# A state-space block: C products two units at a time, TensorE's order changed, softplus summed by TensorE

### Which function is being tuned?

```python
xn = layernorm(x) * (1 + scale) + shift
x_in, z = split(xn @ in_proj_w.T)
u = silu(causal_conv(x_in))
dt_r, B, C = split(u @ x_proj_w.T)
dt = softplus(dt_r @ dt_proj_w.T + dt_proj_b)
h = h * exp(dt * A) + (dt * u) * B        # along the sequence
y = sum_n(h * C) + u * D
out = x + gate * ((y * silu(z)) @ out_proj_w.T)
```

### What does the change do?

- GpSimd multiplies two units in one instruction (2048 elements), four a step instead of eight; both are released together, when both have been scanned. `make_xdt` moves to the start of the next step and is followed by `mark_starts` after the first `last_input_term`.
- VectorE no longer makes dt. ScalarE makes relu(x) into `dtx` besides log(1 + exp(-|x|)) in `sp`; TensorE sums both through the identity (`dt_sum`, four f32 products of 256 columns) into the bank of the projection; ScalarE copies the sum back (`copy_dt`).
- VectorE's `gate_y` stands after the second scan of a step instead of before it.
- TensorE's list is in another order: the sums stand in pairs, those of the last pair of a step (6, 7) after the z projections of the next one, and those of units 4 and 5 at the end of a step, behind `rows_of_out`, `dt_sum` and, by step, `transposes`, `x_proj` (m = 1) or `spread_b` (m = 3).

```diff
+            def dt_sum(g, par, m):
+                need(pe, s_l, NP * g + m + 1)
+                for a in (0, 1):
+                    half = ps_dt[:, a * T:(a + 1) * T]
+                    nc.tensor.matmul(half, ident[:, :], dtx[:, 0, a * T:(a + 1) * T], start=True, stop=False)
+                    last = nc.tensor.matmul(half, ident[:, :], sp[:, a * T:(a + 1) * T], start=False, stop=True)
+                last.then_inc(s_dtsum, 1)
...
             def step(g, par, m):
                 item(g, par, m, 0, in_proj_z, 0)
-                item(g, par, m, 0, skip, 0)
-                item(g, par, m, 0, sum_states, 0)
                 item(g, par, m, 0, in_proj_z, 1)
-                item(g, par, m, 0, sum_states, 1)
+                for i in (6, 7):
+                    item(g, par, m, -1, sum_states, i)
                 if not opens(g, m):
                     item(g, par, m, 6, convolve)
                 item(g, par, m, 7, in_proj_x, 0)
-                item(g, par, m, 0, sum_states, 2)
                 item(g, par, m, 7, in_proj_x, 1)
+                item(g, par, m, 0, skip, 0)
+                for i in (0, 1):
+                    item(g, par, m, 0, sum_states, i)
...
                 item(g, par, m, 2, dt_proj)
                 if exists(g - 1):
                     out_proj(g - 1, 1 - par, m)
-                item(g, par, m, 0, sum_states, 3)
+                for i in (2, 3):
+                    item(g, par, m, 0, sum_states, i)
                 item(g, par, m, 0, skip, 1)
...
+                if exists(g - 1):
+                    rows_of_out(g - 1, 1 - par, m)
+                item(g, par, m, 2, dt_sum)
+                if m == 0 and exists(g + 2):
+                    transposes(g + 2, 0)
+                if m == 1 and exists(g + 1):
+                    x_proj(g + 1, 1 - par, 0)
+                    x_proj(g + 1, 1 - par, 1)
                 if m == 3 and exists(g + 1):
                     spread_b(g + 1, 1 - par, 0)
-                item(g, par, m, 0, sum_states, 5)
...
+                    spread_b(g + 1, 1 - par, 1)
...
+                for i in (4, 5):
+                    item(g, par, m, 0, sum_states, i)
                 if m == 0 and exists(g + 2):
                     transposes(g + 2, 1)
...
-                need(act, s_dt, M)
+                need(act, s_dts, 32 * M)
+                nc.scalar.activation(dtx[:, 0, :], ps_dt, ACT.Relu)
                 nc.scalar.activation(sp[:, :], ps_dt, ACT.Abs).then_inc(s_abs, 1)
...
+            def copy_dt(g, par, m):
+                need(act, s_dtsum, NP * g + m + 1)
+                nc.scalar.activation(dtx[:, 0, :], ps_dt, ACT.Copy).then_inc(s_dt, 1)
...
                     copy_result(g - 1, 1 - par, m)
+                item(g, par, m, 2, copy_dt)
                 item(g, par, m, 1, decays, 0, 2)
...
-            def make_dt(g, par, m):
-                M = NP * g + m
-                need(dve, s_dts, 32 * M)
-                need(dve, s_l, M + 1)
-                v.scalar_tensor_tensor(out=dtx[:, 0, :], in0=ps_dt, scalar=0.0, in1=sp[:, :],
-                                       op0=ALU.max, op1=ALU.add).then_inc(s_dt, 1)
...
                     item(g, par, m, 0, input_terms, k, 1)
+                    item(g, par, m, 0, scan_unit, k, 1)
+                    item(g, par, m, 0, input_terms, k, 2)
                     if k == 0:
                         item(g, par, m, -1, gate_y)
-                    item(g, par, m, 0, scan_unit, k, 1)
-                    item(g, par, m, 0, input_terms, k, 2)
-                    if k == 1 and not opens(g, m):
-                        item(g, par, m, 2, make_dt)
                     item(g, par, m, 0, scan_third, k, 0)
...
-                hb = h[:, i % NH, :, :]
+                two = h[:, n:n + 2, :, :]
...
-                need(pool, s_scan, unit + 1)
-                nc.gpsimd.tensor_tensor(hb, hb, c_bc[:, par, n, :][:, None, :].to_broadcast([P, NB, T]),
-                                        ALU.mult).then_inc(s_hc, 1)
+                need(pool, s_scan, unit + 2)
+                nc.gpsimd.tensor_tensor(two, two, c_bc[:, par, n:n + 2, :][:, :, None, :].to_broadcast([P, 2, NB, T]),
+                                        ALU.mult).then_inc(s_hc, 2)
...
             def step(g, par, m):
-                item(g, par, m, 1, wait_xdt)
-                item(g, par, m, -1, weight_states, 7)
+                item(g, par, m, -1, weight_states, 6)
+                if not opens(g, m):
+                    item(g, par, m, 1, make_xdt)
+                    item(g, par, m, 1, wait_xdt)
+                item(g, par, m, 0, last_input_term, 0)
                 if not opens(g, m):
                     item(g, par, m, 1, mark_starts)
-                item(g, par, m, 0, last_input_term, 0)
                 item(g, par, m, 0, weight_states, 0)
-                item(g, par, m, 0, weight_states, 1)
                 item(g, par, m, 0, third_input_term)
-                for i in (2, 3):
-                    item(g, par, m, 0, weight_states, i)
+                item(g, par, m, 0, weight_states, 2)
                 item(g, par, m, 0, last_input_term, 1)
-                for i in (4, 5):
-                    item(g, par, m, 0, weight_states, i)
-                item(g, par, m, 2, make_xdt)
-                if not closes(g, m):
-                    item(g, par, m, 0, weight_states, 6)
+                item(g, par, m, 0, weight_states, 4)
```

More of the change, by code:

```diff
@@ L216, in mamba_block @@
         s_l = sem("softplus_log")
+        s_dtsum = sem("softplus_parts_summed")
         s_dt = sem("dt_ready")
@@ L668, in step @@
                     out_proj(g - 1, 1 - par, m)
-                item(g, par, m, 0, sum_states, 3)
+                for i in (2, 3):
+                    item(g, par, m, 0, sum_states, i)
                 item(g, par, m, 0, skip, 1)
[L671 to L675, removed]
+                if exists(g - 1):
[6 more added lines that the diff above has]
+                    x_proj(g + 1, 1 - par, 1)
                 if m == 3 and exists(g + 1):
                     spread_b(g + 1, 1 - par, 0)
-                item(g, par, m, 0, sum_states, 5)
[L679 to L690, removed]
                     spread_b(g + 1, 1 - par, 1)
                 if closes(g, m):
-                    last_out_begun(3)
-                item(g, par, m, 0, sum_states, 7)
+                    for piece in range(NP):
+                        last_out_begun(piece)
+                for i in (4, 5):
+                    item(g, par, m, 0, sum_states, i)
                 if m == 0 and exists(g + 2):
@@ L722, in fill @@
                 spread_b(0, 0, 1)
+                dt_sum(0, 0, 0)
                 whole_in(1, 1, 1)
@@ L726, in fill @@
                 dt_proj(0, 0, 1)
+                dt_sum(0, 0, 1)
             def drain():
+                for i in (6, 7):
+                    sum_states(G - 1, 1, NP - 1, i)
                 for m in range(NP):
@@ L962, in opening @@
                 last_decays(0, 0, 0, 1)
+                copy_dt(0, 0, 2)
                 rstd_of(2)
@@ L993, in fill @@
                 softplus(0, 0, 0)
+                copy_dt(0, 0, 0)
                 conv_input(1, 1, 1)
@@ L999, in fill @@
                 softplus(0, 0, 1)
+                copy_dt(0, 0, 1)
                 mean_of(2)
@@ L1150, in step @@
                     item(g, par, m, 0, scan_last, k, 1)
-                if opens(g, m):
-                    make_dt(0, 0, 2)
             def drain():
@@ L1175, in drain @@
                                     ALU.add).then_inc(s_res, 1)
-            make_dt(0, 0, 0)
-            make_dt(0, 0, 1)
             over_groups(dve, step)
@@ L1185, in weight_states @@
             def weight_states(g, par, m, i):
-                k, n = divmod(i, QN)
+                n = i % QN
                 unit = 2 * QN * (NP * g + m) + i
-                hb = h[:, i % NH, :, :]
+                two = h[:, n:n + 2, :, :]
                 if m == 0 and i == 0:
                     need(pool, s_cl, 16 * (g + 1))
-                need(pool, s_scan, unit + 1)
-                nc.gpsimd.tensor_tensor(hb, hb, c_bc[:, par, n, :][:, None, :].to_broadcast([P, NB, T]),
-                                        ALU.mult).then_inc(s_hc, 1)
+                need(pool, s_scan, unit + 2)
+                nc.gpsimd.tensor_tensor(two, two, c_bc[:, par, n:n + 2, :][:, :, None, :].to_broadcast([P, 2, NB, T]),
+                                        ALU.mult).then_inc(s_hc, 2)
             def last_input_term(g, par, m, k):
```

### What does the profiler show before the change?

How to read it: one execution, slowest core, us unless ns; L and a number is a source line. 1 busy time by engine, 2 the same in 40 slices (tenths; PEclk the granted TensorE clock), 3 DMA queues, 4 the chain that set the end, 5 groups by cost and what they waited for, 6 DMA issues and landing times.

```text
span 3517.1 us, 63452 instructions
## 1 busy us (share of the span) xinstructions
PE 2977.8 (85%) x19444; PEld 1912.8 (54%) x19444; DVE 3356.7 (95%) x2589; ACT 2913.9 (83%) x6446; POOL 3304.7 (94%) x1667
## 2 busy tenths in 40 slices
PE   8688888888888888888888888888888888888877
PEld 4355555555555555555555555555555555555544
DVE  0899999999999999999999999999999999999998
ACT  4788888888888888888888888888888888878775
POOL 0899999999999999999999999999999999999997
PEclk9889999999999998999999999999999999999888
DMA  8655565555565556555556556556556555555532
GB/s 250 202 166 167 175 187 159 178 172 174 173 178 170 175 167 181 169 175 176 172 167 183 165 175 181 164 168 180 170 172 181 173 167 174 177 155 173 158 118 72
DMA packets 279756, 601.45 MB, mean 171 GB/s; under 512 B 29089, under 2 KB 96033, under 8 KB 279426
## 3 DMA queue, kind: packets, MB, share of 16 engines
q1 hardware_dynamic: 279426, 597.34, 56.7%
HBM read 477.96 MB, written 119.28 MB: 170 GB/s over the span
## 4 chain that ended last, share of the span: by engine, by line
POOL 42%; issue 38%; DVE 13%; PE 2%; ACT 2%; POOLq 1%; DMA 1%; SPq 0%; DVEq 0%; ACTq 0%
POOL h L1192 27%; POOL dbu L1201 7%; DVE h L1062 5%; POOL dtx L1217 4%; POOL dbu_third L1210 4%; DVE ps_dbu L1043 3%; DVE h L1093 2%; DVE h L1081 2%; ACT dec L844 1%; POOLq L250 1%; DVE h L1078 1%; PE ps_zo L571 0%; DMA xsh<-xs_rows 0%; DMA xs_rows<-xs 0%; POOL dtx L1226 0%
## 5 line engine op out<-in xcount | busy, mean ns | idle before, releaser
L1192 POOL TENSOR_TENSOR h<-h,c_bc 128x1024 f32<-128x1024 f32 x1022 | 2402.7, 2360 | 93.0 <-DVE h L1062 77.9
L844 ACT ACTIVATE dec<-rep,a_neg 128x256 f32<-128x256 f32 x2816 | 1193.1, 495 | 213.7 <-DVE h L1062 210.6
L1062 DVE TENSOR_TENSOR_SCAN h<-dec,ps_dbu 128x1024 f32<-128x1024 f32 x512 | 1169.3, 2284 | 14.6 <-ACT dec L844 1.3
L559 PE MATMUL ps_sum<-h,fold 128*32 128x256 f32 x8192 | 687.3, 409 | 482.4 <-POOL h L1192 477.8
L1043 DVE TENSOR_TENSOR ps_dbu<-rep,ps_b 128x1024 f32<-128x1024 f32 (+1 forms) x768 | 875.0, 1139 | 26.5
L873 ACT ACTIVATE ps_dbu<-rep,a_neg 128x256 f32<-128x256 f32 x1024 | 446.1, 468 | 241.4 <-DVE h L1081 209.5
L559 PEld LDWEIGHTS ps_sum<-h,fold 128*32 128x32 f32 x8192 | 164.9, 110 | 867.7 <-POOL h L1192 747.4
L539 PE MATMUL ps_zo<-xz,w_in 128*128 128x256 f32 x2048 | 634.6, 464 | 1.7 <-issue 1.5
L1201 POOL TENSOR_TENSOR dbu<-rep,b_bc 128x1024 f32<-128x1024 f32 x256 | 604.6, 2362 | 0.0
L1093 DVE TENSOR_TENSOR_SCAN h<-ps_dbu,dbu 128x512 f32<-128x512 f32 x512 | 593.6, 1201 | 3.4 <-ACT ps_dbu L873 2.9
L539 PEld LDWEIGHTS ps_zo<-xz,w_in 128*128 128x128 f32 x2048 | 453.4, 233 | 185.8 <-issue 114.7
(11 more groups left out here) (130 smaller groups left out, 2618.1 us busy)
## 6 DMA issues: line engine op xcount, KB each, us to landing
rep<-dtx_rows SPq DMA_DIRECT2D x512, 512.0 KB, 4.6
dtx_rows<-dtx SPq DMA_DIRECT2D x256, 256.0 KB, 4.9
xs_rows<-xs SPq DMA_DIRECT2D x128, 262.0 KB, 2.3
xsh<-xs_rows SPq DMA_DIRECT2D x128, 262.0 KB, 3.5
xsh<-xs_rows SPq DMA_DIRECT2D x128, 261.5 KB, 4.3
xsh<-xs_rows SPq DMA_DIRECT2D x128, 261.0 KB, 5.1
xsh<-xs_rows SPq DMA_DIRECT2D x128, 260.5 KB, 5.8
x_ln<-x SPq DMA_DIRECT2D x32, 512.0 KB, 6.7
```

What stands on the lines that cost most here:

```text
L559: last = nc.tensor.matmul(ps_y[j * CB:(j + 1) * CB, a * T:(a + 1) * T], fold[:, :], h[:, i % NH, j, :], start=False, stop=(n == QN - 1))
L844: last = nc.scalar.activation(dec[:, n, j, :], rep[:, k, 0, j, :], ACT.Exp, scale=a_neg[:, 2 * m + k, j, n:n + 1])
L1062: v.tensor_tensor_scan(h[:, n, :, :].rearrange("p c t -> p (c t)"), dec[:, n, :, :].rearrange("p c t -> p (c t)"), ps_dbu[:, :], 0.0, ALU. ...
L1192: nc.gpsimd.tensor_tensor(hb, hb, c_bc[:, par, n, :][:, None, :].to_broadcast([P, NB, T]), ALU.mult).then_inc(s_hc, 1)
```

### What were the times without the change?

| | |
|---|---|
| time, median of 3 | 3519.07 us (3517.42 to 3520.11) |
| the profiled execution, its span | 3518.98 us, 3517.1 us |
| busy: VectorE, GpSimd | 95%, 94% |
| busy: TensorE, ScalarE | 85%, 83% |
| mean granted TensorE clock | 0.932 |
| C product of one unit (L1192, GpSimd) | 2360 ns x1022 |
| `make_dt` (L1029, VectorE) | 683 ns x128 |
| Abs of softplus (L831, ScalarE) | 593 ns x128 |

### What did the forecast say?

VectorE bounds the kernel at 26.45 us a step, but a loop through ScalarE and TensorE was to come last: groups of 108.1 against 105.8 us, 2.3 x 31 = 72 us more, 3590 us (3480 to 3660); slower 0.71.

### Did it help?

Change in run time: +6.8%.

The changed kernel takes 3756.01 us against 3518.24 us, a ratio of 1.0678 (95% interval 1.0661 to 1.0695): 237 us slower. The direction was forecast, the size was not: 72 us were forecast, and the time lies above the range of 3480 to 3660 us.

The account below looks back on a forecast made before the run.

Parts of the forecast that it names:

- The saving of make_dt: VectorE's step loses the 0.68 us make_dt, about 0.6 in starts; if nothing else came last, 128 steps save 77 us.
- The rival in the prediction: TensorE reaches x_proj earlier or VectorE absorbs its lag; 0.6 us less about 0.3 for ScalarE, near 3465 us; faster 0.24.
- The loop through x_proj: At m = 1, VectorE's scans, ScalarE's list, rows_of_out, dt_sum, x_proj and unit 4's sum: 28.95 us until the next first scan.
- The failing step: At m = 0 and 2, ScalarE's list, longer by the Relu, holds back the last scan; the step stays near 26.2 us.
- the term of 8.9 us: ScalarE's decays wait for VectorE's third scan, 8.9 us after the step's first scan began; first term of the 28.95 us.
- 0.6 us for spread_b: At m = 3, spread_b (estimated 1.6 us) on TensorE makes the loop 26.8 us.
- hold back the last scan: At m = 0 and 2, ScalarE's list, about 0.55 us longer by the Relu, delays VectorE's last scan; step near 26.2 us.

Follow-up runs that it names:

- all three sums freed: The changed kernel with transposes and x_proj (with z projections of m = 2) moved, and out_proj split around the sums of units 2 and 3: 3554.9 us, ratio 1.0102.

### Why was the prediction right in direction and a third of the size?

**The main cause.** The changed kernel is 237 us slower because VectorE waits 270.7 us for sums that TensorE does late, where it waited 10.5 us before, against 62.9 us of work that VectorE lost. A further 29.4 us are stops at the start of every second group whose cause the profile doesn't show. The sums are late because TensorE does its list in order, and the new order puts long or blocked work ahead of them: transposes that wait for ScalarE (107.9 us of waits), `dt_sum` with `x_proj` (84.8 us), and dt_proj with out_proj (78.0 us). Moving the transposes alone behind the z projections took 83 us off. Moving x_proj behind the sums of units 4 and 5, with the z projections of m = 2 behind those of units 6 and 7, took 98 us off, and all of these moves together 176 us.

**The saving of make_dt: about right, and outweighed.** The prediction gave 77 us for make_dt if nothing else came last. VectorE's busy time fell by 62.9 us, but its idle time grew by 298.2 us. The rival in the prediction took 0.3 us a step back for ScalarE and called that 3465 us; 0.3 us in 128 steps is 38 us, so its own numbers give about 3480.

**The loop through x_proj: right to about 1%.** The prediction added up, from the third scan, ScalarE's list to the output gate (12.75 us), rows_of_out, dt_sum, x_proj and one sum, and VectorE's way from its first scan to the third: 28.95 us. In the trace after, the decays behind that scan start at 1851.29 us at m = 1 and at 1879.94 us one step on: 28.65 us. The gate took 12.56 us, rows_of_out 1.0, dt_sum 1.7, x_proj 3.6. VectorE's waits at this place, 2.70 us in the group shown and 84.8 us over the run, are close to what 28.95 us against steps of 26.2 makes them: 2.75 us a group, and the 84.8 us are 30 waits of about 2.7 and one of 4.5.

**The failing step: only one block ahead of one sum was followed.** "At m = 0 and 2 ... the step stays near 26.2" took for granted that the other sums come in time. In the sum for m = 1 the same step is the term of 8.9 us from the first scan to the third, which gives `gate_y`, between the two, no wait. Measured, the steps from m = 0 to 3 take 27.15, 32.11, 26.57 and 26.89 us, and m = 1 is 3.2 us over the 28.95: from its first scan (1838.94) to the decays behind the third (1851.29) it is 12.35 us and not 8.9. The difference is a block that the prediction never mentions, though the diff shows its place: the second half of the transposes stands at the end of m = 0's list. Before, it stood behind all eight sums; now the sums of units 6 and 7 come after it. It waits for ScalarE's modulate, the norm's scale and shift of the first half, which ends at 1841.7 us where TensorE is free at 1838.0, and `gate_y` waits 3.37 us for it all. TensorE's waits for modulate rose from 11.4 us over the run to 113.5. This one term is 107.9 us of VectorE's waits (7.4 of them once, at the end, where the kernel before has 7.9), more than the whole forecast. That it is the place in TensorE's list is what the move of the transposes shows: those waits fell to 7.3 us and the time by 83. ScalarE's longer list has a smaller part: without Relu and copy 91.5 of the 107.9 us stay.

At m = 3 the prediction had 0.6 us for spread_b, 19 us over the run, as a delay of the sum behind it. The trace after has 0.5 us of waits for spread_b, and the 29.4 us at every second group, where spread_b was done 2.65 us before VectorE went on (551.18 and 553.83 us); what holds VectorE there stays open.

**A second miss: the third scan.** The prediction had ScalarE's list, longer by the Relu, hold back the last scan by about 0.35 us a step; after, that is 7.6 us over the whole run. The third scan of a step's second half, which comes before it, is held instead, by 78.0 us, for the sum of unit 2; once the transposes and x_proj were moved and that sum stood between the halves of out_proj, the waits of the last scan rose to 37.3 us. So a wait of the predicted kind was there, hidden behind the other. make_dt stood right ahead of that third scan: without it VectorE comes there 0.6 us sooner, and waits 0.6 to 0.9 us in three of the four steps shown. With make_dt back and no dt_sum the waits are 9.1 us; how much of this is make_dt and how much dt_sum was not divided. In the step m = 3 TensorE idles 2.34 us for GpSimd's pair and 1.04 us for silu_u (ScalarE's silu of the convolution), and its granted clock in the stretch behind is 0.82; at m = 1, where it did not idle for the pair and 1.00 us for silu_u, the same stretch has 1.00 (the granted clock stands behind the busy time and its count):

```profile
1796.70:1806.00 9.30, 8.26 (x52) 0.82 0.70 233
...
1854.20:1862.00 7.80, 6.80 (x54) 1.00 0.48 173
...
1841.70:1848.30 6.60, 6.57 (x21) 0.61 0.30 106
...
1811.70:1815.50 3.80, 3.80 (x24) 1.00 0.54 202
```

From dt_proj to the sum of unit 2 it is 6.20 us in the first stretch and 4.51 in the second: 1.69 us, more than the 0.88 us that VectorE waits there, and in the second stretch it does not wait at all. The rest of the two stretches is alike: from the start of silu_u (1797.92 and 1855.42 us) dt_proj begins after 0.89 us and VectorE is ready for the scan after 7.07 us in both. That the clock and not the wait for silu_u is the larger part is read from these two stretches; no run kept the clock up to test it. With the transposes and x_proj moved, splitting out_proj around the sums of units 2 and 3 took this wait from 72.2 to 9.6 us. The third line is the second half of the transposes and the z projections behind their wait of 3.72 us: these z projections take 5.73 us, against 3.72 in the step before (fourth line, granted 1.00). So 2.0 us more are lost behind that wait, in clock. The Trainium skill, "TensorE: Matmul & The Clock Gate", What's actually happening, gives a busy TensorE 2.4 GHz and an idle one 1.2; the granted 1.00 of the stretch with the least idle time ahead, and the 0.61 and 0.82 behind longer idle times, agree.

**What the softplus part did.** With make_dt put back on VectorE, and dt_sum, Relu and copy taken out, the kernel takes 3611.6 us: this part cost 144 us here, although it frees the busiest engine. Its 1.7 us on TensorE stand ahead of the sum of unit 4, and VectorE's waits ahead of the first scans fell from 84.8 to 5.5 us without it. **What stays open:** with make_dt back and the transposes moved the kernel takes 3565 us, 45 us over the one before; 40.0 us of waits ahead of the third scan are most of that. The pairs of C products, the place of gate_y and the rest of the order were not tried apart. With all three sums freed and the softplus part kept it takes 3554.9 us: 35 us of loss, with 37.3 us of waits for ScalarE's decays, 31.8 at the first input term of a group for spread_b, and 21.6 ahead of the first scans.

### What carries over to other kernels?

Where an engine works through its list in order, read a reordering item by item: for each result that the busiest engine waits for, list what now stands ahead of it and what each of those waits for, on every variant of the step. One block that waits 3.7 us once in four steps cost more (83 us, by moving it) than a saving of 0.6 us in every step was worth (62.9 us of VectorE's work). A wait that is removed can be taken over by the next in line: one change took 63 us of waits away and gave 25 us of time.

### What did the runs show of the hardware?

GpSimd's product of 128x2048 f32 takes 4530 ns, two of 128x1024 take 2 x 2360 = 4720: the pair saves 190 ns, 4%. The Trainium skill, "GPSIMD Engine Reference", Elementwise — side-by-side cycle accounting, has 4497 ns for an f32 add of 2048 elements; this product is within 1% of it. GpSimd's busy time fell by 74 us, and its idle time grew from 212 to 522 us. TensorE's waits for GpSimd became fewer and each longer (477.8 us in 492 waits before, 206.9 us in 141 after), and 173.2 us in 118 waits for silu_u came, where there were 1.5. What the pairs have to do with that, apart from the new order, no run shows.

Here TensorE did not pass a blocked product by: the z projections behind the transposes began only after these (1842.64 us), and the transposes' own weight load waited as well (4.20 us). The Trainium skill, "PSUM — Partial Sum Buffer", Engine vs sequencer instructions, says that products start and complete in program order; the trace agrees, with the 3.72 us.
